# Attention scores built from key differences: what it does to an eight-batch fused kernel

## The chip, the cores and the metric

The kernel runs on one core of one Trainium2 chip. The metric is device time in microseconds (us) for one execution; lower is better. The kernel before takes 2194.76 us, the median of three runs that lie between 2194.64 and 2196.5 us.

## The reference, cut to what matters

The program is one transformer-like block over 8 batches. Each batch has 640 tokens (512 image tokens, made by a small contraction, and 128 text tokens) of width 256.

```
h = concat(einsum('bhid,oi,od->bho', x, weighted_sum, weight), txt)   # (8, 640, 256)
n = layernorm(h)
Q, K, V = n W_Q + b_Q, n W_K + b_K, n W_V + b_V                       # 16 heads of 64
h = h + softmax(Q K^T / 8) V  W_O + b_O
h = h + ffn(layernorm(h))      # 256 -> 768 -> 256, gated, with 16-bit activation and 4-bit weight rounding
```

Results must hold to nearly fp32 accuracy. So Q and K are each split into two fp16 parts (high and low), and a product of the two is made of three fp16 products: high by high, high by low, low by high.

## The kernel before, in words

Everything is written by hand: each engine has its own instruction list, and semaphores join them. No scheduler is involved, so the order in the code is the order on each engine.

The program has three stages. First the token contraction, the first layernorm and the weight preparation. Then attention: 64 slots, one for each batch b (8) and each pair of heads s (8 pairs; a slot is S = 8b + s). Last the feed-forward part, which needs a maximum over all batches and so can't overlap attention.

**A slot.** The scores of a slot are 10 units u: two halves of 320 queries by five key tiles j of 128 keys. A unit N = 10 S + u goes through this chain: `scores(N)` on TensorE (PE) fills one PSUM area of two banks (one for each head), `exponentials(N)` on ScalarE (ACT) reads it and writes `probs`, a ring of 10 buffers, `attend(N)` on PE multiplies with V, and GpSimd (POOL) adds the `probs` of the five key tiles for the softmax sums (four adds in each half, line L402). There is only one score area, so `scores(N + 1)` waits until `exponentials(N)` has read it (semaphore `prob_ready`).

Softmax needs a shift, minus the row's maximum. It is taken from the high parts alone, one slot ahead: ten `top_tile` products on PE (L506), each reduced by VectorE (DVE) in `maximum` (L998), joined by `to_unit` (L1002, L1007), transposed by `max_row` on PE (L495) and copied by ACT (`move_rows`, L740) to `nm_row`. In `scores` it is a fourth pass: `unit` times `nm_row` (L523). Each pass is two matmuls, one for each head, which use different halves of the array's rows and so run together.

**The PE list.** `pe_slot` runs five steps p = 0 to 4: `scores(2p)`, a top tile for the next slot, half a projection for slot S + 2 (p = 0, 1: Q; p = 2, 3: K; L485), a "small" job, at p = 4 also `max_row`, then `scores(2p + 1)`, a top tile, and the attends of older units. The small jobs share one PSUM bank. At p = 1 it is the softmax sum (L547); at p = 2 and, in even slots, at p = 4, tiles of V (L556). In other steps it is an output tile "O" (12 matmuls, L565; s, p = (0,0), (0,3), (1,3), (1,4), (2,0), (2,3), (3,0), (7,0), (7,3), (7,4)) or a transpose "L" of the second layernorm's result (L571; in s = 5 and 6). DVE empties an O tile (`add_output`, L1035), ACT the others. The next small job waits for that.

**Q and K parts.** When a projection is complete, ACT writes its high part (`hi_part`, L735) and DVE its low part (`lo_part`, L993). The next projection uses the same PSUM banks and waits for the low part (`proj_free`).

**Second layernorm.** When a batch's output is complete, in slot s = 3 of the next batch, DVE runs `normalise2` in one piece at p = 2: statistics of five tiles (L1042), a serial chain of small operations for 1/sqrt(var) (L931 to L949), and five tiles of normalising (L954). `maximum2` (L1048) follows at s = 4, p = 0.

Of the kernel before, what the change touches and what calls it, by code (L numbers as in the profile page):

```python
# [26 lines left out]
B = 8  # L27
T_IMG, T_TXT = 512, 128
T = T_IMG + T_TXT
TT = T // 128  # L30
# [15 lines left out]
RING = 10  # L46
# [24 lines left out]
def build(nc, xT, txt, ws, wb, wq, wk, wv, wo, bq, bk, bv, bo, w_up, w_gate, w_down, out):  # L71
    ctx = ExitStack()
    with ctx:
# [77 lines left out]
        a = [ab_at]  # L151
        QH, QL, KH, KL = ([place(f"{n}{i}", [128, T], F16, a) for i in range(SETS)] for n in ("QH", "QL", "KH", "KL"))
        nm_row = [place(f"nm_row{i}", [128, T], F16, a) for i in range(2)]
        v_part = [place(f"v_part{i}", [128, TT, 256], F32, a) for i in range(2)]
        probs = place("probs", [128, RING, 2, HT], F32, a)
# [3 lines left out]
        assert a[0] <= h_at  # L159
# [67 lines left out]
        q_hi_ready, k_hi_ready = sem("q_hi_ready"), sem("k_hi_ready")  # L227
        unit_zeroed, unit_ready, nmax_joined, nm_ready = sem("unit_zeroed"), sem("unit_ready"), sem("nmax_joined"), sem("nm_ready")
# [136 lines left out]
        def _(pool):  # L365
# [20 lines left out]
            pool.wait_ge(proj_full, 1)  # L386
            for S in range(SLOTS):
# [35 lines left out]
        def _(pe):  # L423
# [85 lines left out]
            def scores(N):  # L509
# [159 lines left out]
        def _(act):  # L669
# [62 lines left out]
            def hi_part(wi, S):  # L732
                dst, ready = ((QH, q_hi_ready), (KH, k_hi_ready))[wi]
                act.wait_ge(proj_full, n_proj[("Q", "K")[wi], S] + 1)
                fn(dst[S % SETS][:, :].rearrange("p (a n) -> p a n", a=2), proj[:, :, 0:HT], ACT.Identity,  # L735
                   bias=b_scaled[:, wi, S % PAIRS:S % PAIRS + 1]).then_inc(ready, 1)
# [58 lines left out]
            for S in range(2):  # L795
                for wi in range(2):
                    hi_part(wi, S)
                    if 2 * S + wi < 3:
                        small_read(("V", 0, 2 * S + wi))
            move_rows(0)  # L800
# [52 lines left out]
        def _(dve):  # L853
# [70 lines left out]

            def row_stats(n, last_moments, between=lambda: None):
# [5 lines left out]
                v.memset(rs[:, 2, :], 0.0)  # L931
                for j in range(TT):
                    ins = v.bn_aggr(bn2[:, j, :], bn6[:, j, :])
                link(ins)
                y, vh, t, u = (rs[:, i, :] for i in range(4))
                var = bn2[:, :, 1]
                link(v.tensor_scalar(u, var, LN_EPS, None, ALU.add))
                link(v.tensor_scalar(t.bitcast(U32), u.bitcast(U32), 1, None, ALU.logical_shift_right))

                v.tensor_scalar(vh, u, 0.5, None, ALU.mult)  # L940
                link(v.tensor_scalar(y.bitcast(I32), t.bitcast(I32), -1.0, 1597463007.0, ALU.mult, ALU.add))
                link(v.tensor_tensor(t, y, y, ALU.mult))
                link(v.tensor_tensor(t, t, vh, ALU.mult))
                link(v.tensor_scalar(t, t, -1.0, 1.5, ALU.mult, ALU.add))
                link(v.tensor_tensor(y, y, t, ALU.mult))
                for _ in range(2):
                    link(v.tensor_tensor(t, y, y, ALU.mult))
                    link(v.tensor_tensor(t, t, vh, ALU.mult))
                    link(v.scalar_tensor_tensor(y, t, 1.5, y, ALU.subtract, ALU.mult))  # L949
                assert link.n == NORM  # L950

            def normalise(dst, src, ready):
                for j in range(TT):
# [35 lines left out]
            def lo_part(wi, S):  # L989
                hi, lo, hi_ready = ((QH, QL, q_hi_ready), (KH, KL, k_hi_ready))[wi]  # L990
                two = lambda t: t[S % SETS][:, :].rearrange("p (a n) -> p a n", a=2)
                dve.wait_ge(hi_ready, S + 1)
                v.scalar_tensor_tensor(two(lo), proj[:, :, 0:HT], b_scaled[:, wi, S % PAIRS:S % PAIRS + 1], two(hi), ALU.add, ALU.subtract).then_inc(proj_free, 1)  # L993
# [43 lines left out]
            def normalise2(b):  # L1037
                if b:
                    dve.wait_ge(small_full, n_small["L", b - 1, TT - 1] + 1)
                dve.wait_ge(small_free, n_small["O", b, 1, TT - 1] + 1)  # L1040
                for i in range(TT):
                    ins = v.bn_stats(bn6[:, i, :], h2[:, i, :])  # L1042
# [216 lines left out]
```

## Time and profile before

| what | before |
|---|---|
| median of 3 runs | 2194.76 us |
| profiled execution | 2195.78 us, span 2194.1 us |
| mean granted TensorE clock over the span | 0.947 of full |
| PE busy | 1850.7 us (84%) |
| DVE busy | 1472.7 us (67%) |
| ACT busy | 1028.2 us (47%) |
| POOL busy | 858.6 us (39%) |
| chain that ended last, by engine | PE 51%, issue 16%, DVE 15%, ACT 10%, POOL 7% |

The profiled execution is 1.7 us longer than its own span and 1.0 us longer than the median. The span is the time from the first to the last instruction. "Issue" is time in which an engine waited for nothing that the profile shows. A share of busy time is an average over stages that differ, so the rows below are taken from stretches of the attention stage.

### The profile page before, as it was taken

To read this page: it belongs to the slowest core of one execution; us is meant where nothing else is said; L and a number is where in the kernel's file an instruction comes from. 1 tells how busy PE (TensorE), PEld (TensorE's weight loads), DVE (VectorE), ACT (ScalarE), POOL (GpSimd) and SP (SyncE) were. 2 spreads that over 40 slices of the span, in tenths; PEclk is the share of its full clock that TensorE was granted. 3 is DMA by queue.
4 is the path that set the end of the run, shared out by engine and by line. 5 is a ranking of instruction groups with operands and counts; after the bars stand their busy time and mean duration, and the time that the engine had idled before them with its cause. 6 is when DMAs were issued, how large, how long until landed. Compare 5 with 4: busy or idle time off the path is not lost.

```text
span 2194.1 us, 41595 instructions
## 1 busy us (share of the span) xinstructions
PE 1850.7 (84%) x15836; PEld 1074.6 (49%) x15836; DVE 1472.7 (67%) x2123; ACT 1028.2 (47%) x1568; POOL 858.6 (39%) x589
## 2 busy tenths in 40 slices
PE   7886999989998999899899989998998978885059
PEld 6773444544554455455445544554554436653048
DVE  5674666666667666766666676667667636598986
ACT  2222555445444544454454445444544523497920
POOL 0132555445454554454454545544544530032000
PEclk9997999999999999999999999999999998998579
DMA  7340000001000100010010001000100100033633
GB/s 282 119 145 25 13 15 17 13 13 37 18 15 13 37 13 15 15 39 13 13 37 18 14 13 37 14 15 16 39 13 13 38 12 12 24 150 133 219 116 124
DMA packets 68493, 105.86 MB, mean 48 GB/s; under 512 B 11248, under 2 KB 51824, under 8 KB 68336
## 3 DMA queue, kind: packets, MB, share of 16 engines
q1 hardware_dynamic: 56224, 85.43, 12.4%
q10 hardware_dynamic: 10704, 12.99, 1.7%
q0 software_dynamic: 1408, 5.24, 0.7%
q8 instruction: 110, 1.80, 0.3%
q14 instruction: 47, 0.39, 0.1%
HBM read 51.52 MB, written 31.46 MB: 38 GB/s over the span
## 4 chain that ended last, share of the span: by engine, by line
PE 51%; issue 16%; DVE 15%; ACT 10%; POOL 7%; ACTq 0%; SPq 0%; DVEq 0%; DMA 0%; POOLq 0%
PE ps L523 13%; PE ps L536 13%; PE ps L485 7%; POOL psum_p L402 7%; PE ps L565 5%; PE ps L662 4%; ACT probs L730 4%; PE ps L556 4%; PE ps L506 3%; DVE nmax L998 2%; DVE QL L993 2%; ACT QH L735 2%; PE ps L431 2%; DVE nmax_all L1002 2%; ACT gq L830 2%
## 5 line engine op out<-in xcount | busy, mean ns | idle before, releaser
L730 ACT ACTIVATE probs<-ps,sc 128x640 f32<-128x640 f32 x640 | 509.4, 796 | 803.5 <-PE ps L523 801.6
L998 DVE TENSOR_REDUCE nmax<-ps 128x2 f32<-128x640 f32 x640 | 524.0, 819 | 493.7 <-PE ps L506 492.8
L402 POOL TENSOR_TENSOR psum_p<-psum_p,probs 128x640 f32<-128x640 f32 x384 | 593.0, 1544 | 360.1 <-ACT probs L730 358.5
L536 PE MATMUL ps<-probs,v_part 128*64 128x320 f32 x2560 | 422.9, 452 | 0.0
L402 POOL TENSOR_TENSOR psum_p<-probs 128x640 f32<-128x640 f32 x128 | 197.0, 1539 | 457.6 <-ACT probs L730 457.6
L506 PE MATMUL ps<-KH,QH 64*128 64x320 f16 x1280 | 195.4, 302 | 60.9 <-DVE nmax L998 59.9
L536 PEld LDWEIGHTS ps<-probs,v_part 128*64 128x64 f32 x2560 | 157.2, 137 | 167.7 <-issue 89.1
L523 PE MATMUL ps<-QH,KH 64*128 64x320 f16 x1280 | 200.1, 309 | 11.8 <-ACT probs L730 6.8
L523 PE MATMUL ps<-QL,KH 64*128 64x320 f16 x1280 | 193.5, 299 | 0.0
L523 PE MATMUL ps<-nm_row,unit 64*128 64x320 f16 x1280 | 193.2, 298 | 0.2 <-ACT nm_row L740 0.2
L523 PE MATMUL ps<-QH,KL 64*128 64x320 f16 x1280 | 193.3, 299 | 0.0
L523 PEld LDWEIGHTS ps<-QH,KH 64*128 64x128 f16 x1280 | 61.5, 93 | 259.9 <-issue 128.8
L662 PE MATMUL ps<-down_hi,oh 128*128 128x256 f16 x240 | 66.4, 277 | 99.7 <-DVE ol L1207 99.7
L1012 DVE RECIPROCAL inv<-sums 128x320 f32<-128x320 f32 x64 | 137.1, 2143 | 6.6 <-ACT sums L762 6.6
L556 PE MATMUL ps<-wv_hi,X 128*128 128x256 f16 x640 | 121.5, 274 | 14.0 <-DVE h L1035 14.0
L485 PE MATMUL ps<-X,wk_hi 128*128 128x320 f16 x512 | 91.8, 302 | 47.7 <-DVE QL L993 47.7
L431 PE MATMUL ps<-w,xbuf 128*128 128x256 f32 x512 | 116.3, 388 | 16.1 <-DMA xbuf<-x_t 13.0
L431 PEld LDWEIGHTS ps<-w,xbuf 128*128 128x128 f32 x512 | 99.2, 195 | 31.0 <-issue 14.3
L506 PEld LDWEIGHTS ps<-KH,QH 64*128 64x128 f16 x1280 | 62.9, 95 | 92.8 <-DVE nmax L998 66.8
L565 PE MATMUL ps<-wo_hi,o_hi 128*128 128x256 f16 x320 | 88.6, 277 | 19.7 <-DVE h L1035 16.8
L485 PE MATMUL ps<-X,wq_hi 128*128 128x320 f16 x512 | 94.5, 308 | 1.0 <-DVE X L973 1.0
L565 PE MATMUL ps<-wo_lo,o_hi 128*128 128x256 f16 x320 | 88.4, 276 | 0.0
(179 smaller groups left out, 3061.5 us busy)
## 6 DMA issues: line engine op xcount, KB each, us to landing
inv_all<-inv SPq DMA_DIRECT2D x504, 40.0 KB, 1.9
xbuf<-x_t SPq DMA_DIRECT2D x32, 512.0 KB, 3.5
u_scratch<-ubuf SPq DMA_DIRECT2D x48, 320.0 KB, 2.2
uin<-u_scratch SPq DMA_DIRECT2D x30, 512.0 KB, 3.4
h_scratch<-h_all POOLq DMA_DIRECT2D x8, 640.0 KB, 3.9
h<-h_scratch SPq DMA_DIRECT2D x8, 640.0 KB, 4.3
h_scratch<-h SPq DMA_DIRECT2D x8, 640.0 KB, 3.5
hin<-h_scratch SPq DMA_DIRECT2D x10, 512.0 KB, 4.9
```

The source lines that it names most:

```text
L402: pool.tensor_tensor(dst, src, probs[:, N % RING, :, :], ALU.add).then_inc(sum_done, 1)
L431: last = mm(ps[:, i, 0:D], xbuf[i][:, k, d, :], w2[:, k, d, :], start=n == 0, stop=n == KT * DC - 1)
L485: last = mm(proj[:, half, 0:HT], lhs(wt, part), rhs(xp, part, half), start=n < 2, stop=n >= 10)
L506: last = mm(peak[:, h, :], QH[S % SETS][rows, t * 128:(t + 1) * 128], KH[S % SETS][rows, half * HT:(half + 1) * HT], start=True, stop=True)
L523: last = mm(score[:, h, :], lhs[rows, :], rhs[rows, :], start=n == 0, stop=n == 3)
L536: last = mm(av[64 * h:64 * h + 64, :], v_part[S // 2 % 2][:, j, c:c + 64], probs[:, N % RING, h, :], start=j == 0, stop=j == TT - 1)
L556: last = mm(small[:, (j % 2) * 256:(j % 2) * 256 + 256], X[:, at_x:at_x + 128], wt[:, k, c * 256:(c + 1) * 256], start=n == 0, stop=n == 5)
L565: last = mm(small[:, 0:D], ot[:, p, i * 128:(i + 1) * 128], wt[:, p, :], start=n == 0, stop=n == 11)
L662: last = mm(ps[:, 4 * k + j, 0:D], ot[k][:, f, j * 128:(j + 1) * 128], wt[:, f * D:(f + 1) * D], start=m == 0, stop=m == 3 * FT - 1)
L730: fn(probs[:, N % RING, :, :], score, ACT.Exp, scale=S_SCORE).then_inc(prob_ready, 1)
L998: v.tensor_reduce(nmax[:, half, 2 * t:2 * t + 2], peak, op=ALU.max, axis=AX.X, negate=True).then_inc(top_free, 1)
L1012: v.reciprocal(inv[:, :], sums[:, :]).then_inc(inverted, 1)
```

## The change

The three parts of the change all lie in the attention stage.

1. **Key differences.** For key tile 0 of a half, `scores` is as before, with four passes. For key tiles 1 to 4 it doesn't start a new sum in PSUM. The area still holds k(j-1)·q - max, and the three passes add (k(j) - k(j-1))·q to it, which gives k(j)·q - max. The shift pass isn't needed again. For this K must exist as a difference: ACT writes K once more in fp32 (`k32`), POOL subtracts neighbouring tiles (`delta`: `dk`, 512 columns), ACT rounds `dk` to fp16 (`delta_high`: `dk_hi`), and POOL subtracts again for the low part (`delta_low`, into columns 128 and on of `KL`). DVE's part of KL shrinks from 640 columns to 128. `proj_free` for K is now given by the copy to `k32`. The ring of `probs` shrinks from 10 to 8 buffers to make room.
2. **Orders inside a half step.** ACT does `hi_part` before the exponentials of the second unit, not after. DVE does `lo_part` and `add_output` before the second maximum, not after.
3. **Second layernorm in pieces.** `normalise2` is spread over ten steps, from s = 1, p = 4 to s = 4, p = 2, and `maximum2` moves to s = 4, p = 4.

The core of the diff:

```diff
-RING = 10
+RING = 8
...
+            def delta(S):
+                pool.wait_ge(proj_free, n_proj["K", S] + 1)
+                pool.wait_ge(dk_lo_ready, S)
+                pool.tensor_tensor(dk[:, :], k32[:, 128:T], k32[:, 0:DK], ALU.subtract).then_inc(dk_ready, 1)
+
+            def delta_low(S):
+                pool.wait_ge(dk_hi_ready, S + 1)
+                pool.tensor_tensor(KL[S % SETS][:, 128:T], dk[:, :], dk_hi[S % 2][:, :], ALU.subtract).then_inc(dk_lo_ready, 1)
...
                     if j == 0:
+                        if S + 1 < SLOTS:
+                            (delta_low if half else delta)(S + 1)
                         continue
...
-                    pe.wait_ge(proj_free, n_proj["K", S] + 1)
+                    pe.wait_ge(proj_free, n_proj["Q", S] + 1)
+                    pe.wait_ge(k_lo_ready, S + 1)
+                if u == 1:
+                    pe.wait_ge(dk_lo_ready, S + 1)
...
-                for n, (lhs, rhs) in enumerate(((KH[k][:, keys], QH[k][:, queries]), (KH[k][:, keys], QL[k][:, queries]),
-                                                (KL[k][:, keys], QH[k][:, queries]), (unit[:, :], nm_row[S % 2][:, queries]))):
+                hi = dk_hi[S % 2][:, (j - 1) * 128:j * 128] if j else KH[k][:, keys]
+                passes = [(hi, QH[k][:, queries]), (hi, QL[k][:, queries]), (KL[k][:, keys], QH[k][:, queries])]
+                if j == 0:
+                    passes.append((unit[:, :], nm_row[S % 2][:, queries]))
+                for n, (lhs, rhs) in enumerate(passes):
...
-                        last = mm(score[:, h, :], lhs[rows, :], rhs[rows, :], start=n == 0, stop=n == 3)
+                        last = mm(score[:, h, :], lhs[rows, :], rhs[rows, :], start=j == 0 and n == 0, stop=n == len(passes) - 1,
+                                  skip_group_check=j > 0)
...
+                if wi:
+                    act.wait_ge(dk_ready, S)
+                    act.wait_ge(k_lo_ready, S)
+                    fn(two(k32), proj[:, :, 0:HT], ACT.Identity, bias=bias).then_inc(proj_free, 1)
+
+            def delta_high(S):
+                act.wait_ge(dk_ready, S + 1)
+                fn(dk_hi[S % 2][:, :], dk[:, :], ACT.Copy).then_inc(dk_hi_ready, 1)
...
-                    exponentials(N + 1)
                     if p == 1 and S + 2 < SLOTS:
                         hi_part(0, S + 2)
                     if p == 3 and S + 2 < SLOTS:
                         hi_part(1, S + 2)
+                    exponentials(N + 1)
                     if p == 4 and S + 1 < SLOTS:
                         move_rows(S + 1)
+                    if p == 0 and S + 1 < SLOTS:
+                        delta_high(S + 1)
...
+            def second_norm(b, s, p):
+
+                if (s, p) in ((1, 4), (2, 0), (2, 3), (3, 0), (3, 1)):
+                    moments2(b, ((1, 4), (2, 0), (2, 3), (3, 0), (3, 1)).index((s, p)))
+                if (s, p) == (3, 1):
+                    row_moments(link2[b])
+                if (s, p) == (3, 2):
+                    first_step(link2[b])
+                if (s, p) == (3, 4):
+                    next_steps(link2[b])
+                if s == 4 and p < 3:
+                    normalise2(b, ((0, 1), (2,), (3, 4))[p])
+                if (s, p) == (4, 4):
+                    maximum2(b)
```

On ACT, a stretch of one slot before (S = 3 from p = 0 on). `L730` are the exponentials, `L747` saves a finished output half, `L735` the high parts, `L762` the softmax sums, `L767` V, `L740` the shift row:

```order
L730 ACTIVATE probs<-ps,sc 128x640 x3
L747 ACTIVATE o_raw_128<-ps 128x320
L730 ACTIVATE probs<-ps,sc 128x640
L735 ACTIVATE QH_111<-ps,b_scaled 128x640
L762 ACTIVATE sums<-ps 128x320
L730 ACTIVATE probs<-ps,sc 128x640 x2
L767 ACTIVATE v_part_124<-ps 128x512
L730 ACTIVATE probs<-ps,sc 128x640 x2
L735 ACTIVATE KH_117<-ps,b_scaled 128x640
L730 ACTIVATE probs<-ps,sc 128x640
```

The same stretch after, where the exponentials are `L756`, `L767` is `k32` (`k_110`) and `L771` is `dk_hi`:

```order
L756 ACTIVATE probs<-ps,sc 128x640 x2
L771 ACTIVATE dk_hi_113<-dk 128x512
L756 ACTIVATE probs<-ps,sc 128x640
L782 ACTIVATE o_raw_132<-ps 128x320
L763 ACTIVATE QH_115<-ps,b_scaled 128x640
L756 ACTIVATE probs<-ps,sc 128x640
L797 ACTIVATE sums<-ps 128x320
L756 ACTIVATE probs<-ps,sc 128x640 x2
L802 ACTIVATE v_part_128<-ps 128x512
L756 ACTIVATE probs<-ps,sc 128x640
L763 ACTIVATE KH_121<-ps,b_scaled 128x640
L767 ACTIVATE k_110<-ps,b_scaled 128x640
L756 ACTIVATE probs<-ps,sc 128x640 x2
```

The high parts now stand ahead of one exponential each, and two operations are new in a slot.

On DVE, one slot before, from the last maximum of p = 0 on (`L998` maxima, `L993` low parts, `L1012` the reciprocal of the sums, `L1002` and `L1007` the shift, `L1023` the scaled output):

```order
L998 TENSOR_REDUCE nmax<-ps 128x2 x3
L993 SCALAR_TENSOR_TENSOR QL_114<-ps,b_scaled,QH_111 128x640
L998 TENSOR_REDUCE nmax<-ps 128x2
L1012 RECIPROCAL inv<-sums 128x320
L998 TENSOR_REDUCE nmax<-ps 128x2 x3
L1002 TENSOR_TENSOR nmax_all<-nmax 128x10
L1007 TENSOR_SCALAR nm_cols<-nmax_all 128x10
L993 SCALAR_TENSOR_TENSOR KL_120<-ps,b_scaled,KH_117 128x640
L998 TENSOR_REDUCE nmax<-ps 128x2
L1023 TENSOR_TENSOR o_norm<-o_raw_128,inv_all 128x640
```

And after:

```order
L1052 TENSOR_REDUCE nmax<-ps 128x2 x2
L1042 SCALAR_TENSOR_TENSOR QL_118<-ps,b_scaled,QH_115 128x640
L1052 TENSOR_REDUCE nmax<-ps 128x2 x2
L1066 RECIPROCAL inv<-sums 128x320
L1052 TENSOR_REDUCE nmax<-ps 128x2 x2
L1047 TENSOR_TENSOR KL_124<-k_110,KH_121 128x128
L1052 TENSOR_REDUCE nmax<-ps 128x2
L1056 TENSOR_TENSOR nmax_all<-nmax 128x10
L1061 TENSOR_SCALAR nm_cols<-nmax_all 128x10
L1052 TENSOR_REDUCE nmax<-ps 128x2
L1077 TENSOR_TENSOR o_norm<-o_raw_132,inv_all 128x640
```

Each low part moved ahead by one maximum, and KL became a short operation that reads `k32` instead of PSUM.

## Rows read from the trace of the kernel before

**Rows 1.** Busy time by stretch: two batches of attention, feed-forward.

```profile
core 0: us, PE busy (x) PEld busy (x) DVE busy (x) ACT busy (x) POOL busy (x), PEclk, DMA share, GB/s
...
784.60:985.60 201.00, 181.99 (x1670) 96.91 (x1668) 132.77 (x178) 97.46 (x154) 98.58 (x64) 0.97 0.08 21
...
1815.00:2194.00 379.00, 249.38 (x1877) 183.01 (x1876) 297.30 (x373) 206.04 (x257) 36.62 (x52) 0.85 0.33 112
```

**Rows 2.** Waits, 400 to 1600 us: total us, times, longest.

```profile
ACT probs L730 <- PE ps L523: 616.6, 382, 9.5
...
PE ps L506 <- DVE nmax L998: 42.6, 7, 7.1
...
PE ps L485 <- DVE QL L993: 36.1, 48, 0.8
...
PE ps L565 <- DVE h L1035: 12.0, 12, 1.0
...
PE ps L495 <- DVE KL L993: 6.1, 6, 1.0
...
PE ps L523 <- ACT probs L730: 2.2, 7, 0.4
```

**Rows 3.** Timeline, 805 to 808 us: start, duration, engine, line.

```profile
805.17 1.54 POOL L402 TENSOR_TENSOR psum_p<-psum_p,probs 128x640 f32<-128x640 f32 x1 [1.48 <-ACT probs L730]
805.29 1.44 DVE L1002 TENSOR_TENSOR nmax_all<-nmax 128x10 f32<-128x10 f32 x1
...
805.55 0.31 PE L523 MATMUL ps<-QH,KH 64*128 64x320 f16 x2
...
805.97 0.30 PE L523 MATMUL ps<-nm_row,unit 64*128 64x320 f16 x2
...
806.10 0.30 PE L506 MATMUL ps<-KH,QH 64*128 64x320 f16 x2
...
806.84 0.48 DVE L1035 SCALAR_TENSOR_TENSOR h<-ps,sc,h 128x256 f32<-128x256 f32 x1
...
807.38 0.28 PE L556 MATMUL ps<-wv_hi,X 128*128 128x256 f16 x1 [0.98 <-DVE h L1035]
```

**Rows 4.** Timeline, 816 to 822 us, steps 1 and 2 of a slot.

```profile
816.51 0.72 PE L485 MATMUL ps<-X,wq_hi 128*128 128x320 f16 x4
...
817.06 0.43 PE L485 MATMUL ps<-X,wq_lo 128*128 128x320 f16 x2
...
819.56 0.79 ACT L735 ACTIVATE QH<-ps,b_scaled 128x640 f16<-128x640 f32 x1
...
820.23 0.44 ACT L762 ACTIVATE sums<-ps 128x320 f32<-128x320 f32 x1
820.27 0.30 PE L506 MATMUL ps<-KH,QH 64*128 64x320 f16 x2
820.38 0.88 DVE L993 SCALAR_TENSOR_TENSOR QL<-ps,b_scaled,QH 128x640 f16<-128x640 f32 x1 [0.55 <-ACT QH L735]
...
821.32 0.72 PE L485 MATMUL ps<-X,wk_hi 128*128 128x320 f16 x4 [0.75 <-DVE QL L993]
```

**Rows 5.** Timeline of DVE in a slot with the second layernorm.

```profile
876.02 1.72 DVE L1042 BATCH_NORM_STATS2 bn<-h 128x6 f32<-128x256 f32 x5
...
878.25 1.22 DVE L937 TENSOR_SCALAR rs<-bn 128x5 f32<-128x5 f32 x1
...
881.28 0.17 DVE L942 TENSOR_TENSOR rs<-rs 128x5 f32<-128x5 f32 x1
```

**Rows 6.** Timeline of PE in the same slot.

```profile
885.76 0.45 PE L506 MATMUL ps<-KH,QH 64*128 64x320 f16 x2 [7.06 <-DVE nmax L998]
...
888.48 0.45 PE L523 MATMUL ps<-QH,KH 64*128 64x320 f16 x2
...
891.57 0.30 PE L506 MATMUL ps<-KH,QH 64*128 64x320 f16 x2
```

**Rows 7.** The same slot in stretches of 2 us (columns as in Rows 1).

```profile
878.00:880.00 2.00, 0.70 (x9) 0.29 (x8) 1.90 (x7) 1.26 (x2) 1.83 (x2) 1.00 0.28 71
...
886.00:888.00 2.00, 2.00 (x10) 0.77 (x8) 1.68 (x4) 0.00 (x0) 0.00 (x0) 0.50 0.00 0
```

**Rows 8.** By line: times run, duration ns least/median/most, first and last start.

```profile
L1002 DVE TENSOR_TENSOR nmax_all<-nmax x64: 169/1442/1507, 192.4 to 1756.2; 128x10 f32<-128x10 f32 x64
...
L381 POOL TENSOR_TENSOR h_all<-h_all,bo_row x8: 2878/2888/2896, 89.9 to 168.5; 128x1280 f32 x8
```

More of the change, by code:

```diff
@@ L151, in build @@
         a = [ab_at]
+        DK = T - 128
+        k32 = place("k32", [128, T], F32, a)
+        dk = place("dk", [128, DK], F32, a)
+        dk_hi = [place(f"dk_hi{i}", [128, DK], F16, a) for i in range(2)]
         QH, QL, KH, KL = ([place(f"{n}{i}", [128, T], F16, a) for i in range(SETS)] for n in ("QH", "QL", "KH", "KL"))
@@ L923, in _, with row_moments, first_step, next_steps @@
             NORM = 2 + 3 + 4 + 3 + 3
+            y, vh, t, u = (rs[:, i, :] for i in range(4))
+            def row_moments(link):
+                v.memset(rs[:, 2, :], 0.0)
+                for j in range(TT):
+                    ins = v.bn_aggr(bn2[:, j, :], bn6[:, j, :])
+                link(ins)
+                link(v.tensor_scalar(u, bn2[:, :, 1], LN_EPS, None, ALU.add))
+                link(v.tensor_scalar(t.bitcast(U32), u.bitcast(U32), 1, None, ALU.logical_shift_right))
+                v.tensor_scalar(vh, u, 0.5, None, ALU.mult)
+                link(v.tensor_scalar(y.bitcast(I32), t.bitcast(I32), -1.0, 1597463007.0, ALU.mult, ALU.add))
+            def first_step(link):
+                link(v.tensor_tensor(t, y, y, ALU.mult))
+                link(v.tensor_tensor(t, t, vh, ALU.mult))
+                link(v.tensor_scalar(t, t, -1.0, 1.5, ALU.mult, ALU.add))
+                link(v.tensor_tensor(y, y, t, ALU.mult))
+            def next_steps(link):
+                for _ in range(2):
+                    link(v.tensor_tensor(t, y, y, ALU.mult))
+                    link(v.tensor_tensor(t, t, vh, ALU.mult))
+                    link(v.scalar_tensor_tensor(y, t, 1.5, y, ALU.subtract, ALU.mult))
+                assert link.n == NORM
             def row_stats(n, last_moments, between=lambda: None):
@@ L930, in row_stats, with normalise @@
                 dve.wait_ge(norm_chain, NORM * n + 1)
[L931 to L953, printed above, removed]
+                row_moments(link)
+                first_step(link)
+                next_steps(link)
+            def normalise(dst, src, ready, tiles=range(TT)):
+                for j in tiles:
                     v.tensor_scalar(dst[:, j, :], src(j), bn2[:, j, 0:1], rs[:, 0, j:j + 1], ALU.subtract, ALU.mult).then_inc(ready, 1)
@@ L989, in lo_part @@
             def lo_part(wi, S):
[L990 to L993, printed above, removed]
+                k = S % SETS
+                two = lambda t: t.rearrange("p (a n) -> p a n", a=2)
+                if wi == 0:
+                    dve.wait_ge(q_hi_ready, S + 1)
+                    v.scalar_tensor_tensor(two(QL[k][:, :]), proj[:, :, 0:HT], b_scaled[:, 0, S % PAIRS:S % PAIRS + 1], two(QH[k][:, :]),
+                                           ALU.add, ALU.subtract).then_inc(proj_free, 1)
+                else:
+                    dve.wait_ge(k_hi_ready, S + 1)
+                    dve.wait_ge(proj_free, n_proj["K", S] + 1)
+                    v.tensor_tensor(KL[k][:, 0:128], k32[:, 0:128], KH[k][:, 0:128], ALU.subtract).then_inc(k_lo_ready, 1)
             def maximum(S, i):
@@ L1035, in add_output, with moments2, normalise2 @@
                 v.scalar_tensor_tensor(h2[:, i, :], small[:, 0:D], S_OUT, h2[:, i, :], ALU.mult, ALU.add).then_inc(small_free, 1)
-            def normalise2(b):
-                if b:
-                    dve.wait_ge(small_full, n_small["L", b - 1, TT - 1] + 1)
-                dve.wait_ge(small_free, n_small["O", b, 1, TT - 1] + 1)
-                for i in range(TT):
-                    ins = v.bn_stats(bn6[:, i, :], h2[:, i, :])
-                row_stats(B + b, ins)
-                normalise(xn2, lambda j: h2[:, j, :], xn2_ready)
+            link2 = [Ready(dve, norm_chain, NORM * (B + b)) for b in range(B)]
+            def moments2(b, i):
+                dve.wait_ge(small_free, n_small["O", b, 1, i] + 1)
+                ins = v.bn_stats(bn6[:, i, :], h2[:, i, :])
+                if i == TT - 1:
+                    link2[b](ins)
+            def normalise2(b, tiles):
+                if b and 0 in tiles:
+                    dve.wait_ge(small_full, n_small["L", b - 1, TT - 1] + 1)
+                normalise(xn2, lambda j: h2[:, j, :], xn2_ready, tiles)
             def maximum2(b):
@@ L1058, in dve_slot @@
                         o_low(S - 2)
+                    if p == 1 and S + 2 < SLOTS:
+                        lo_part(0, S + 2)
                     if p == 2 and S:
                         invert_sums(S - 1)
+                    if p == 3 and S + 2 < SLOTS:
+                        lo_part(1, S + 2)
                     if p == 4 and S:
                         scale_output(S - 1)
+                    if outs[p]:
+                        add_output(*outs[p])
                     if top_use(S, p, 1):
```

32 lines of the change are left out of this document (18 added, 14 removed).

## The prediction

> **What bounds the kernel now.** I first read the busy time by stretch. In two hundred microseconds of attention (one batch) PE is busy for 182 of 201 us, DVE for 133, ACT for 97 and POOL for 99 [rows 1]. So PE's own list bounds attention, and its 19 us of idle time per batch are the second thing to look at. The feed-forward part has DVE ahead of PE and isn't touched.
>
> The table of waits names these idle times [rows 2]. Between 400 and 1600 us, six batches, PE waited 42.6 us for the maximum L998 (7 times, once per batch, about 7 us), 36.1 us for the low part of Q (48 times, every slot), 12.0 us for the emptied output tile ahead of the next O, with a like row for V (12 times each), and 6.1 us for KL ahead of `max_row`. For the exponentials it waited 2.2 us in all: ACT is off PE's path, although it is late in its own turn (616.6 us of ACT's idle time is waiting for scores).
>
> **Part 1, the shift pass.** A unit with four passes starts at 805.55 and its last pass at 805.97, and the next group comes 0.13 later [rows 3]. So a pass costs about 0.135 us of PE's list. 8 of 10 units in each of 64 slots lose it: 512 × 0.135 = 69 us. What follows in PE's list doesn't wait for anything that got later with it: after a unit's last pass PE has a top tile and either half a projection or attends to do, which is more than the 0.8 us of an exponential in most steps (hence only 2.2 us of waits [rows 2]). This slack doesn't shrink, since it lies behind the scores. I take 69 us; the bounds are 69 and 0 (if each unit waited for its exponential instead).
>
> The cost is new work elsewhere. ACT gets `k32`, of the same shape as the high part, 0.79 us [rows 4], and `dk_hi`, 512 columns, at most as much: 1.5 us on 12. DVE's KL falls from 0.88 us to perhaps 0.2. POOL gets two operations on 512 columns. Nearest rows: 640 columns in 1.54 us [rows 3], 1280 in 2.89 us [rows 8], so 1.2 us each, 2.4 per slot on 12.3. They stand at j = 0 of each half, where POOL has no add to do and waits for an exponential anyway. With 15 us of work in a slot of 22, POOL keeps up, so the ring of 8 doesn't bind either. Worst case: an fp16 output doubles `delta_low`; POOL then has 16 us, still hidden. Cost 0, as long as POOL's slot is shorter than PE's.
>
> **Part 2, the orders.** At step 1 the high part of Q could start when the projection's last matmul ends, 817.49 (817.06 + 0.43). It started at 819.56, behind an exponential; QL ran 820.38 to 821.26, and the K projection began at 821.32 where PE had issued its last work at 820.27 [rows 4]. Without the wait it would have begun about 0.23 after that, at 820.50, so the stall is 0.82 us. With the high part ahead of the exponential, QL ends about 1.7 us after 817.5, at 819.2, before PE can want it, even with PE's list shorter. 62 slots × 0.82 = 51 us. The lower bound: QL is still 0.3 late, 32 us; the upper is the whole 51.
>
> For the O tiles: DVE's `add_output` stood behind the maximum and the blocked L1002 and started at 806.84; the next small job began at 807.38 instead of 806.33 [rows 3], 1.05 us. Four of these per batch from the second on and one in the first, 29 in all: 30 us. Now the add comes ahead of the maximum and is done before the step ends.
>
> What it costs: at step 3 ACT does KH and `k32` ahead of the exponential of unit 7. The projection's start to its end is 0.98, KH starts a `k32` 0.67 later (819.56 to 820.23 is the spacing of two ACT operations [rows 4]), and that frees ACT 0.67 later again, 2.3 us after the projection's start. Unit 7 without a small job ahead is ready at 1.65. So the exponential is 0.7 late, and PE, which has a top tile and two attends (1.45 us) against 1.0 + 0.7, stalls 0.3. With an O tile at step 3 the copies hide under it. Moreover `add_output` at p = 4 pushes the second maximum back by 0.5, of which some 0.3 reaches PE. Together about 1 us per batch and a little in the first: 9 us lost; bounds 0 and 25 (0.4 in each slot).
>
> **Part 3, the layernorm.** DVE starts it at 876.02 and PE's next top tile, held up by `top_free`, starts at 885.76 after 7.06 us of idling [rows 5, 6]. In it the granted clock falls to 0.50, its level of 1.2 GHz, and PE has run at that level for the 5.8 us from 885.76 to 891.57 [rows 6, 7]. At full clock this work would take about half, so I add 2.5 us: 9.6 us per batch, 7 batches, 67 us in all. In pieces, each piece makes the next maximum late. The first (one `bn_stats` at a fifth of 1.72 us, the aggregates, and two operations of the kind that took 1.22 us [rows 5]) is 2.5 us, of which about 2 reach PE; the second, four links at 0.2 (0.17 and the wait) is 0.8, the third six links, 1.2. Either may also wait for a POOL add (below). I put 4.5 us for the sum, with bounds of 1 and 9.6. No stall among them is near 7 us, so the clock should stay up. Gain: 7 × 5.1 = 36 us, bounds 0 and 60. At the tail four `bn_stats` run between the last output tiles: 1.3 us.
>
> **The sum.** 69 + 51 + 30 + 36 - 9 + 1 = 178 us. From the profiled execution's 2195.8 us this gives 2018, from the median, which is 1.0 lower, 2017. I say 2017.
>
> **DVE and POOL collide.** L1002 joins ten numbers. It takes 0.169 us at best and 1.442 in the median [rows 8]; it started at 805.29, just behind a POOL add of 805.17, and both ended at 806.7 [rows 3]. So DVE operations of this kind wait out a POOL operation, and the change gives POOL 20% more work in a slot 10% shorter, DVE a new operation with two SBUF inputs (KL), and puts the layernorm's links among POOL's adds. The Trainium skill, "SBUF — State Buffer", section "Who interferes with whom", says that VectorE and GpSimd share one pair of ports as an exclusive lock, and that a VectorE instruction with two SBUF inputs blocks fully against a GpSimd one that reads SBUF. The trace agrees in L1002 (1.44 against 0.17). By that rule each link of the layernorm could pay up to one POOL add, and the gain of part 3 would go (2017 + 36 = 2053); by the trace, where L942 took 0.17 while POOL was idle [rows 5], it is undecided.
>
> **Rivals.**
> - *The collisions land on PE.* The layernorm in pieces gains nothing (36 us lost) and a late maximum costs PE 0.35 in each slot (22): 2017 + 58 = 2075. For it: the 1.44 above. Against: DVE is busy for 133 of 201 us, and a late maximum has two steps of slack.
> - *Exponentials take the place of the pass.* Each unit waits for the one before, so the 69 us are lost: 2086. For it: there is one score area. Against: 2.2 us of such waits in 1200.
> - *All stalls go.* The layernorm hides fully (67 instead of 36) and the 9 us don't appear: 2017 - 40 = 1977. For it: a DVE at 66%; if each piece falls where a maximum has slack.
> - *Slower, POOL becomes the bound.* POOL's list in a slot is 8 × 1.54 = 12.3 us plus the two differences. If those held it so long that the list passed PE's present slot of about 25 us (201 / 8), that is, over 6.4 us each, exponentials would wait for the ring of 8 and PE for them. At 7 us each a slot is 26.3 and the kernel 2195 + 64 × 1.2, about 2270. Against: 1.2 us by the nearest rows; nothing shows a factor of five.
>
> **How the numbers follow.** Forecast 0.64, collisions 0.14, exponentials 0.06, all stalls gone 0.13, slower 0.03. The forecast's own spread is 1995 to 2045 (part 3 at its ends, the new stalls at 25). To leave at most 2 in 10 out I reach to 1985 below and 2062 above. Faster by over 0.2% (4.4 us, about what can be told from no change): 0.96; within it 0.01; slower 0.03.
>
> **What would show it.** In the profile after: the row of the shift pass x256 where it was x1280 (two matmuls in 2 units of each of 64 slots); PE busy in a batch down by 9 us and the batch at about 178 us; no row "PE waits for QL" and none for the emptied tile; `k32` near 0.79 and `dk` near 1.2; the granted clock at 1.00 through the layernorm slots, with the longest wait of PE for a maximum under 3 us. A new row of PE waiting for an exponential, some 0.3 us once or twice a slot, would be the cost named above. Wrong would be: long waits of ACT for POOL (`sum_done`), a PE wait for a maximum in every slot, or `o_norm` and KL at over 1.5 us in the mean.

## The result, and the profile after

| | before | after |
|---|---|---|
| time, median of 4 runs each | 2194.7 us | 2050.1 us (2046.3 to 2059.2) |
| ratio, 95% interval | | 0.935 (0.932 to 0.938) |
| profiled execution, span | 2195.8, 2194.1 us | 2059.2, 2057.5 us |
| attention's end (the next `all_reduce` on POOL starts) | 1815.1 us | 1665.4 us |

The forecast was 2017, so the change brought 145 us where 178 were expected. The time lies in the range of 1985 to 2062, 33 us above the forecast. The profiled execution is the slowest of its four, for a reason outside the change (last point below).

Busy time by stretch in the profile after: batch 3 (the same one as in [rows 1]), batch 2, and the time after attention. Columns: us, then PE, PEld, DVE, ACT, POOL busy with instruction counts, granted clock, DMA share, GB/s.

```profile
733.69:913.78 180.09, 171.91 (x1542) 90.35 (x1540) 137.30 (x179) 108.88 (x171) 117.85 (x80) 1.00 0.08 23
...
552.16:733.69 181.53, 173.25 (x1542) 90.82 (x1540) 137.54 (x179) 108.86 (x170) 117.76 (x80) 0.99 0.08 23
...
1665.40:2057.50 392.10, 250.10 (x1876) 183.38 (x1876) 297.36 (x373) 205.51 (x257) 36.56 (x52) 0.84 0.32 108
```

Against [rows 1], batch 3 went from 201.0 to 180.1 us: PE has 10.1 us less to do and idles for 8.2 us instead of 19.0. In batch 2, where the granted clock fell once more (last section), PE has 8.7 us less to do (forecast 9). POOL has 19 us more (19.2 forecast: 8 times 2.4), ACT 11, DVE 4.5.

The passes with `nm_row`, after and before: times, busy us, mean ns.

```profile
L548 PE MATMUL ps<-nm_row,unit 64*128 64x320 f16 x256 | 38.5, 297 | 0.0
...
L523 PE MATMUL ps<-nm_row,unit 64*128 64x320 f16 x1280 | 193.2, 298 | 0.2 <-ACT nm_row L740 0.2
```

The waits of the profile after, 400 to 1500 us: total us, times, longest.

```profile
ACT probs L756 <- PE ps L548: 419.1, 415, 4.7
...
DVE KL L1047 <- ACT k L767: 71.8, 43, 1.7
...
DVE QL L1042 <- ACT QH L763: 45.3, 49, 1.1
PE ps L525 <- DVE nmax L1052: 32.2, 30, 1.8
...
PE ps L548 <- ACT probs L756: 7.5, 29, 0.4
PE ps L514 <- DVE nm_cols L1061: 6.6, 12, 0.7
```

These are the successors of [rows 2]. PE's rows for QL (36.1 us before) and for the emptied O tile (12.0 and 12.0) are gone. The 7 us wait for a maximum has become 30 short ones, the longest 1.8. A wait for `nm_cols` ahead of `max_row` stands where the one for KL stood, and the wait for the exponential grew from 2.2 us (7 times) to 7.5 (29 times, 0.4 at most).

By line in the profile after: times run, duration ns least/median/most.

```profile
L767 ACT ACTIVATE k<-ps,b_scaled x64: 786/787/788, 176.2 to 1589.4; 128x640 f32<-128x640 f32 x64
...
L771 ACT ACTIVATE dk_hi<-dk x64: 618/620/629, 178.5 to 1598.4; 128x512 f16<-128x512 f32 x64
...
L396 POOL TENSOR_TENSOR dk<-k x64: 1259/1270/1274, 177.2 to 1596.3; 128x512 f32<-128x512 f32 x64
...
L400 POOL TENSOR_TENSOR KL<-dk,dk_hi x64: 1152/1161/1165, 179.2 to 1605.9; 128x512 f16<-128x512 f32 x64
...
L1056 DVE TENSOR_TENSOR nmax_all<-nmax x64: 169/1166/1415, 189.9 to 1609.3; 128x10 f32<-128x10 f32 x64
```

The prices of the new work were near: 0.79 for `k32`, 1.27 and 1.16 for POOL's two, 0.29 for KL where 0.2 was put, and the fp16 output cost nothing extra. What was wrong is what their places cost.

### The profile page after: what moved, and what is told of

The parts are those of the page before. It is cut to its first block, busy times and chain, and to the rows that moved or that the text cites. A ratio compares the mean times of both kernels' runs of the same rounds, so it can differ in the third digit from the quotient of the medians.

```text
span 2057.5 us, 40076 instructions
## 1 busy us (share of the span) xinstructions
PE 1781.8 (87%) x14812; PEld 1025.6 (50%) x14812; DVE 1504.7 (73%) x2123; ACT 1117.4 (54%) x1696; POOL 1010.6 (49%) x717
## 4 chain that ended last, share of the span: by engine, by line
PE 60%; issue 16%; DVE 10%; ACT 9%; POOL 4%; SPq 0%; ACTq 0%; DMA 0%; DVEq 0%; POOLq 0%
PE ps L548 14%; PE ps L562 13%; PE ps L504 10%; PE ps L591 5%; ACT probs L756 4%; PE ps L582 4%; PE ps L688 4%; PE ps L525 4%; POOL psum_p L421 3%; PE ps L450 2%; DVE nmax L1052 2%; PE ps L573 2%; ACT gq L869 2%; ACT ubuf L851 1%; DVE inv L1066 1%
## 5 line engine op out<-in xcount | busy, mean ns | idle before, releaser
L756 ACT ACTIVATE probs<-ps,sc 128x640 f32<-128x640 f32 x640 | 508.7, 795 | 543.1 <-PE ps L548 542.9
L548 PE MATMUL ps<-QH,dk_hi 64*128 64x320 f16 x1024 | 159.7, 308 | 18.2 <-ACT probs L756 13.8
L548 PEld LDWEIGHTS ps<-QH,dk_hi 64*128 64x128 f16 x1024 | 49.8, 93 | 221.7 <-ACT probs L756 111.5
L548 PE MATMUL ps<-QL,dk_hi 64*128 64x320 f16 x1024 | 154.6, 298 | 0.0
L1042 DVE SCALAR_TENSOR_TENSOR QL<-ps,b_scaled,QH 128x640 f16<-128x640 f32 x64 | 56.5, 883 | 65.4 <-ACT QH L763 65.4
L1077 DVE TENSOR_TENSOR o_norm<-o_raw,inv_all 128x640 f32<-128x640 f32 x63 | 99.7, 1582 | 6.3 <-DMA inv_all<-inv 3.3
```

The lines of the kernel that those rows point to most:

```text
L756: fn(probs[:, N % RING, :, :], score, ACT.Exp, scale=S_SCORE).then_inc(prob_ready, 1)
```

## The experiments

Each ran in three rounds beside the kernel before, in three groups. The kernel before had a median of 2196.5 us beside diff_only, orders_only, norm_whole and orders_old, 2195.1 beside k_late, copy_added, no_chain and pool_free, and 2195.0 beside norm_pool and both (2194.7 beside the kernel after). So a difference of two runs of different groups is uncertain by some 2 us more than their own spread.

**A slot** is measured from one `nm_row` copy of ACT to the next in the timeline (the chain that closes a slot on PE and ACT); it comes out the same to 0.02 us in most batches. In the first batch (no O tiles, no second layernorm):

| slots 0 to 6 of batch 0 | us |
|---|---|
| before | 21.95 21.79 22.44 22.17 22.45 22.16 22.45 |
| diff_only | 22.62 20.39 21.59 20.86 21.59 20.85 21.60 |
| orders_only | 21.75 20.32 21.76 20.69 21.76 20.69 21.76 |
| copy_added | 22.60 20.99 22.39 21.36 22.38 21.37 22.39 |
| norm_whole and after | 22.67 20.22 21.03 20.70 21.03 20.69 21.03 |
| k_late | 19.82 19.49 20.68 19.80 20.83 19.94 20.70 |

The two slots in which the second layernorm stands (s = 3 and 4), the median of batches 1 to 4:

| | slot 3 | slot 4 |
|---|---|---|
| norm_whole | 29.3 | 21.1 |
| after | 23.9 | 25.2 (23.6 in batch 3) |
| pool_free | 22.5 | 21.9 |
| norm_pool | 21.9 | 21.6 |
| no_chain | 21.5 | 21.0 |

**diff_only: part 1 alone.** The kernel after with the old orders on ACT and DVE and the layernorm in one piece:

```diff
+                    exponentials(N + 1)
                     if p == 1 and S + 2 < SLOTS:
                         hi_part(0, S + 2)
                     if p == 3 and S + 2 < SLOTS:
                         hi_part(1, S + 2)
-                    exponentials(N + 1)
```

> Part 1 alone: key differences and the ring of 8, with the orders on ACT and DVE and the layernorm as before. If the shift pass is worth what its rows say (512 passes of 0.135 us) and the new operations hide, the time is 2195 - 69 = 2126, at most 10 us above that for k32 standing between KH and the next user of the projection banks. If units now wait for the exponential before them, the gain is under 35 us (over 2160) and PE's wait for the exponentials grows from 2 us to tens of us.

Measured: 2146.4 us, ratio 0.977 (0.976 to 0.979), between the two values expected. Part 1 is worth 50 us and not 69. PE's row for QL, in 400 to 1500 us:

```profile
PE ps L504 <- DVE QL L1042: 39.9, 45, 0.9
```

In the kernel before it is 32.3 us (43 times) in the same stretch. All waits of PE add up to 120.0 us there against 105.2 before, which is 2.6 us more in each batch, or about the 20 us that are missing. With the old orders the copies stand behind the exponential, so this isn't the cost of the place that copy_added measures below. Which new operation lengthens these waits wasn't separated.

**orders_only: part 2 alone**, on the kernel before (the diff above the other way round, and DVE's `add_output`, `lo_part` ahead of the second maximum).

> Part 2 alone, on the kernel before: high parts ahead of the second exponential, low parts and the emptied tile ahead of the second maximum. If the stall of 0.82 us for QL (62 slots) and of 1.05 us for the emptied tile (29 times) are what it takes away, the time is 2195 - 81 = 2114, and both rows are gone from PE's waits. If another wait stands right behind them (the maximum that is now later), the gain is under 50 us: over 2145, with a new row of PE waiting for L998's maximum in each slot.

Measured: 2111.9 us, ratio 0.962 (0.960 to 0.963), 85 us faster. Here the step was right: 81 were expected. The waits for QL and for the emptied tile aren't in its trace, and PE's for the exponential are 2.9 us in 1200.

**norm_whole: parts 1 and 2**, the layernorm in one piece:

```diff
-                if (s, p) in ((1, 4), (2, 0), (2, 3), (3, 0), (3, 1)):
-                    moments2(b, ((1, 4), (2, 0), (2, 3), (3, 0), (3, 1)).index((s, p)))
-                if (s, p) == (3, 1):
+                if (s, p) == (3, 2):
+                    for i in range(TT):
+                        moments2(b, i)
                     row_moments(link2[b])
-                if (s, p) == (3, 2):
                     first_step(link2[b])
...
+                    normalise2(b, range(TT))
+                if (s, p) == (4, 0):
                     maximum2(b)
```

> The kernel after with the second layernorm in one piece again at s = 3, p = 2 (parts 1 and 2 alone). The prediction put 36 us on part 3, so it gives 2050 + 36 = 2086. Read from the slots in the two traces, the pieces save only 1 to 3 us per batch, 7 to 20 in all, which gives 2057 to 2070. In its trace slot 3 should be long (29 to 31 us) and slot 4 as short as an undisturbed one (21 us).

Measured: 2062.7 us, ratio 0.940 (0.938 to 0.941), as read from the slots. Parts 1 and 2 add up: alone they brought 50.1 and 84.6, 134.7 in all, and together 133.8. On top of part 2, part 1 brings 49.1. The pieces of the layernorm bring 12.6 us, where 36 were expected.

**orders_old: parts 1 and 3**, the old orders.

> The kernel after with the orders on ACT and DVE as before (parts 1 and 3 alone). If the parts add up, this costs the 81 us of part 2 less the new stall of 0.45 us in some 35 slots (16 us): 2050 + 65 = 2115. If they overlap (the layernorm's pieces hide the same waits), it is under 2095.

Measured: 2148.0 us, ratio 0.979 (0.976 to 0.981). This missed both values: without the new orders the pieces bring nothing at all over diff_only (2146.4), so the orders are worth 98 us on top of the other two, not 65. In the median of batches 1 to 4 the pieces take 4.6 us off slot 3 (30.3 in diff_only, 25.7 here) and put 5.0 on slot 4 (21.8 and 26.8). In slot 4, PE's waits for maxima reach 3.6 us, where they are 1.8 with the new orders.

**copy_added: what the copy costs by its place.** orders_only with an ACT copy of K behind KH, KL waiting for it, and a ring of 8; no differences, all four passes.

```diff
+                if wi:
+                    act.wait_ge(k_copied, S)
+                    fn(k_copy[:, :].rearrange("p (a n) -> p a n", a=2), proj[:, :, 0:HT], ACT.Identity,
+                       bias=b_scaled[:, wi, S % PAIRS:S % PAIRS + 1]).then_inc(k_copied, 1)
...
                 dve.wait_ge(hi_ready, S + 1)
+                if wi:
+                    dve.wait_ge(k_copied, S + 1)
```

> Part 2 alone (2112 us) plus one ACT operation per slot: a copy of K to fp32 behind KH, which DVE's low part of K waits for; no differences, four passes in every unit, a ring of 8. Theory: the place of k32 costs 20 us or more, with KL at its full 0.88 us behind it up to 35: 2132 to 2147. Rival (the copy hides, as the prediction had it for most slots): 2112 to 2118.

Measured: 2127.6 us (2125.1 to 2138.4), ratio 0.970 (0.966 to 0.974), 15.7 over orders_only; by the two ratios it is 18. The value lies below the theory's 2132 and well above the rival's 2118. By the slots it is 0.5 to 0.75 in most slots without an O tile at step 3 (up to 1.2 in slot 4, and none in slot 3 of the batches with a layernorm), 0 in slots with an O tile at step 3, and 0.86 in the first slot, 16.2 in all. With the new orders the removed passes then bring 49 + 16 = 65, near the 69, if the copy costs the same beside the differences, which this run can't show.

PE waits for maxima here, in 400 to 1500 us, and in orders_only:

```profile
PE ps L508 <- DVE nmax L1006: 50.9, 26, 7.1
...
PE ps L506 <- DVE nmax L998: 42.9, 7, 7.1
```

The 19 waits more are short ones, at the end of slots 4 to 6: KL, at its full 0.88 us and behind the copy, holds up the maxima.

In the kernel with the differences the place can be read in the timeline, where KL is short. orders_only, steps 3 and 4 of slot 3 of batch 0: start, duration, engine, line, in brackets the idle time before it.

```profile
277.25 0.72 PE L485 MATMUL ps<-X,wk_hi 128*128 128x320 f16 x4
...
278.28 0.79 ACT L735 ACTIVATE KH<-ps,b_scaled 128x640 f16<-128x640 f32 x1 [0.26 <-PE ps L485]
...
278.97 0.79 ACT L730 ACTIVATE probs<-ps,sc 128x640 f32<-128x640 f32 x1
279.11 0.88 DVE L993 SCALAR_TENSOR_TENSOR KL<-ps,b_scaled,KH 128x640 f16<-128x640 f32 x1 [0.92 <-ACT KH L735]
...
281.77 0.44 PE L495 MATMUL ps<-ident,nm_cols 128*128 128x128 f16 x5 [0.59 <-DVE nm_cols L1007]
```

norm_whole, the same place:

```profile
280.81 0.72 PE L504 MATMUL ps<-X,wk_hi 128*128 128x320 f16 x4
...
281.83 0.79 ACT L763 ACTIVATE KH<-ps,b_scaled 128x640 f16<-128x640 f32 x1 [0.26 <-PE ps L504]
...
282.53 0.79 ACT L767 ACTIVATE k<-ps,b_scaled 128x640 f32<-128x640 f32 x1
283.20 0.80 ACT L756 ACTIVATE probs<-ps,sc 128x640 f32<-128x640 f32 x1
283.42 0.29 DVE L1047 TENSOR_TENSOR KL<-k,KH 128x128 f16<-128x128 f32 x1 [1.67 <-ACT k L767]
283.63 0.82 DVE L1052 TENSOR_REDUCE nmax<-ps 128x2 f32<-128x640 f32 x1
284.06 0.31 PE L548 MATMUL ps<-QH,dk_hi 64*128 64x320 f16 x2 [0.38 <-ACT probs L756]
...
284.48 1.16 DVE L1056 TENSOR_TENSOR nmax_all<-nmax 128x10 f32<-128x10 f32 x1
...
286.01 0.44 PE L514 MATMUL ps<-ident,nm_cols 128*128 128x128 f16 x5 [1.10 <-DVE nm_cols L1061]
```

From the K projection to `max_row` it is 4.52 us in orders_only and 5.20 with the copy, although PE has fewer passes to do. The copy sits in a chain: it pushes the exponential of unit 7 (PE idles 0.38), and DVE's KL, in front of the maximum, waits for it 1.67 us. The maximum, `to_unit` and `max_row` follow, and there PE idles 1.10 us instead of 0.59. I had priced the first of these and not the second.

**k_late: the copies behind the exponential**, DVE's KL behind `to_unit`.

```diff
                         hi_part(0, S + 2)
+                    exponentials(N + 1)
                     if p == 3 and S + 2 < SLOTS:
                         hi_part(1, S + 2)
-                    exponentials(N + 1)
```

> The kernel after with KH and k32 behind the exponential of unit 7 on ACT, and DVE's short KL behind to_unit. Theory: the 20 us that part 1 is short of its 69 us (50 measured) are the copies KH and k32 standing ahead of the exponential and of the second maximum at step 3; then this gives back most of them, 2050 - 15 to 20 = 2030 to 2035. Rival: the passes themselves are worth less than 0.135 us or hide behind the exponentials everywhere; then nothing changes (2047 to 2053).

Measured: 2055.6 us, ratio 0.936 (0.932 to 0.940). A miss in the total, above both values, though the first batch gained 6 us as reckoned (table). In the later batches it was lost again: slots 0 and 2 took 23.38 instead of 23.20, slot 6 22.09 instead of 21.28, slot 4 up to 27.0. In slots 5 and 6 the copies now stand ahead of the "L" read on ACT, and PE waits for that read (`X`, L806) 0.5 us each in 12 places where the profile after has no such wait. In slot 4 the waits for maxima grew (41.6 us in 400 to 1500, the longest 3.6, against 32.2 and 1.8); which of the two moved orders did that wasn't separated.

**no_chain: what the layernorm's serial chain costs.** The kernel after without the small operations from the aggregates to 1/sqrt(var) in attention.

```diff
                 if (s, p) == (3, 1):
-                    row_moments(link2[b])
-                if (s, p) == (3, 2):
-                    first_step(link2[b])
-                if (s, p) == (3, 4):
-                    next_steps(link2[b])
+                    dve.sem_inc(norm_chain, NORM - 1)
```

> The kernel after without the serial chain of the second layernorm inside attention (the aggregates and the steps for 1/sqrt(var) are left out; statistics, normalising and the maximum stay). If the chain's three pieces are what costs 6 us per batch in slots 3 and 4, at least 4 us per batch go: 2050 - 28 = 2022 or less. If the cost is in the other pieces, under 10 us go.

Measured: 2003.8 us, ratio 0.912 (0.910 to 0.915). The chain costs 46 us, 6.6 in each of seven batches by the times and 6.1 by the slots, and without it the late maxima are gone. The row of 32.2 us shrinks to this, in 400 to 1500 us:

```profile
PE ps L525 <- DVE nmax L1052: 0.3, 1, 0.3
```

Some 8 of the 46 us are the clock's (last section). The granted clock of this trace, third number from the right, is 1.00 in the mean from 400 to 1590 us:

```profile
400.00:1590.00 1190.00, 1158.59 (x10424) 609.85 (x10422) 880.85 (x1060) 738.00 (x1148) 800.24 (x546) 1.00 0.09 24
```

**pool_free: is it DVE's work or its meetings with POOL?** POOL's adds cut to 8 of 320 columns in slots 3 and 4, so most of the softmax sum is left out there.

```diff
+                    few = slice(0, 8) if S % PAIRS in (3, 4) else slice(0, HT)
```

> The kernel after with POOL's adds in slots 3 and 4 of each batch cut to 8 columns of 320 (most of the softmax sum is left out there). DVE's small operations in these slots then don't meet a POOL add of 1.54 us. If the meetings are the larger part of what the layernorm's pieces cost PE, slots 3 and 4 lose at least 3 us per batch of which the layernorm counts most: 2050 - 21 to 30 = 2020 to 2029. If the number of links in the chain is what costs, under 8 us go.

Measured: 2016.5 us, ratio 0.918 (0.915 to 0.921), 34 us faster and a little under the 2020 to 2029 expected; slots 3 and 4 lose 4.7 us per batch of the 6.6. The longest wait for a maximum in 400 to 1500 us is 0.8 us, and the mean granted clock from 400 to 1590 us is 1.00: without the meetings it didn't fall. Not all of it belongs to the chain: slot 3 of the first batch, which has no layernorm, also went from 20.69 to 19.83.

The trace after shows the meetings. DVE in slots 3 and 4 of batch 1:

```profile
449.63 0.34 DVE L971 TENSOR_SCALAR rs<-bn 128x5 f32<-128x5 f32 x1
450.00 0.17 DVE L972 TENSOR_SCALAR rs<-rs 128x5 uint32<-128x5 uint32 x1
450.20 1.44 DVE L974 TENSOR_SCALAR rs<-rs 128x5 f32<-128x5 f32 x1
...
455.42 0.17 DVE L979 TENSOR_TENSOR rs<-rs 128x5 f32<-128x5 f32 x1
455.61 1.55 DVE L980 TENSOR_SCALAR rs<-rs 128x5 f32<-128x5 f32 x1
...
461.30 2.16 DVE L1077 TENSOR_TENSOR o_norm<-o_raw,inv_all 128x640 f32<-128x640 f32 x1
...
464.91 1.19 DVE L986 TENSOR_TENSOR rs<-rs 128x5 f32<-128x5 f32 x1
...
466.94 0.82 DVE L1052 TENSOR_REDUCE nmax<-ps 128x2 f32<-128x640 f32 x1
```

POOL at the same time:

```profile
448.40 3.22 POOL L421 TENSOR_TENSOR psum_p<-psum_p,probs 128x640 f32<-128x640 f32 x2 [0.71 <-ACT probs L756]
...
455.60 1.53 POOL L421 TENSOR_TENSOR psum_p<-probs 128x640 f32<-128x640 f32 x1 [2.87 <-ACT probs L756]
...
461.24 3.62 POOL L421 TENSOR_TENSOR psum_p<-psum_p,probs 128x640 f32<-128x640 f32 x2 [0.81 <-ACT probs L756]
464.82 1.26 POOL L396 TENSOR_TENSOR dk<-k 128x512 f32<-128x512 f32 x1
```

The first POOL row joins two adds, 448.40 to 449.94 and 450.08 to 451.62. Operations on five f32 numbers per row (L971, L974, L980, L986) that started while one of POOL's ran ended with it: 449.97 and 449.94, 451.64 and 451.62, 457.16 and 457.13, 466.10 and 466.08. L972 took 0.17: it started at 450.00, between the two adds. The five aggregates ahead of L971 took 0.15 to 0.17 us each beside the first add, so not every small operation waits. The 14 small operations after the aggregates take 6.8 us in this batch; at 0.17 each they would be 2.4. The Trainium skill, "SBUF — State Buffer", section "Who interferes with whom", names both kinds: instructions with two SBUF inputs, and `tensor_scalar`, which can enter a mode that takes the shared ports. The trace agrees for L986, with two inputs (1.19 against 0.16 later in the chain), and for L974 and L980, each with one (1.44 and 1.55).

**norm_pool: the chain moved to POOL.** There the links stand in line with the adds instead of behind them.

```diff
+            def rsqrt_rows(b):
+                link = Ready(pool, rs_chain, 14 * b)
+                y, vh, t, u = (rs[:, i, :] for i in range(4))
+                pool.wait_ge(agg_ready, b + 1)
...
+                link(pool.tensor_scalar(u, bn2[:, :, 1], LN_EPS, None, ALU.add))
+                pool.tensor_scalar(vh, u, 0.5, None, ALU.mult)
+                link(pool.tensor_scalar(y.bitcast(I32), u.bitcast(I32), -0.5, 1597463007.0, ALU.mult, ALU.add))
+                for n in range(3):
+                    link(pool.tensor_tensor(t, y, y, ALU.mult))
...
+                        if half and S % PAIRS == 3 and S > PAIRS:
+                            rsqrt_rows(S // PAIRS - 1)
```

> The changed kernel with the second layernorm's serial chain (15 linked steps on five numbers per row, down to 1/sqrt(var)) moved from DVE to POOL, at the middle of slot 3 of each batch; DVE keeps the moments. In no_chain, where it was left out, the time fell by 46 us; in pool_free, where POOL's adds were left out beside it, by 34. Theory (what reaches PE is DVE's waiting behind POOL inside the chain, and the fall of the clock that it brings): on POOL the links stand in line with POOL's own adds and DVE's maxima don't wait for them, so nearly all of the 46 comes back: 2004 to 2015, slots 3 and 4 at about 21.6 and 21.2 us instead of 23.9 and 25.3. What it may cost is POOL's own slot: 15 links of 0.1 to 0.3 us with their waits, 3 to 5 us on a list of about 15 in a slot of 21, for one slot in eight; that fits. Rival: the short operations are dear on POOL (1 us each), the list of adds gets 10 us late, the ring of 8 binds and PE waits for exponentials: no better than 2045.

Measured: 2012.6 us (2009.1 to 2015.2), ratio 0.916 (0.913 to 0.918), as expected. POOL in slot 3 of batch 1, the first and the last link and the add behind them:

```profile
453.12 0.28 POOL L409 TENSOR_SCALAR rs<-bn 128x5 f32<-128x5 f32 x1
...
457.21 0.19 POOL L416 TENSOR_TENSOR rs<-rs 128x5 f32<-128x5 f32 x1
457.65 1.53 POOL L440 TENSOR_TENSOR psum_p<-probs 128x640 f32<-128x640 f32 x1 [0.24 <-POOL rs L416]
```

The whole chain takes 4.3 us there (453.12 to 457.40), and ACT has no wait for the ring. What the chain costs now lands on the differences behind it: ACT waits for `dk` 10.7 us in six batches, 3.0 at most, which may be much of the 0.4 and 0.6 us that slots 3 and 4 still have over no_chain; that last step wasn't tried.

**both: norm_pool, and K's copies late only where that costs nothing.**

```diff
+        def late_k(S):
+            use = small_use(S, 3)
+            return not (use and use[0] == "O")
```

> norm_pool, and K's two copies behind the exponential of unit 7 (with KL's first tile behind to_unit) only in slots whose step 3 has no output tile, with the small read ahead of them; in slots with an O tile at step 3 the order of the changed kernel stays. In k_late the first batch gained 6 us (slots of 19.5 to 20.8 instead of 20.7 to 21.0) and the others lost as much as they gained, by the L read behind the copies in slot 4 and 0.18 in each O slot. Theory (those two losses are what hid the gain): this form keeps the first and avoids the second: 8 to 14 us under norm_pool, that is 1992 to 2006. Rival (PE's list catches up with something else in batches 1 to 7 whatever the order, so only the first batch gains): 4 to 6 us under norm_pool.

Measured: 2001.9 us (1999.4 to 2006.2), ratio 0.912 (0.910 to 0.914), 10.7 under norm_pool. By the slots the first batch gives 6.0 us and each of the others 0.7 to 1.7. So the total is as the theory has it, but about half of it lies in the first batch, where the rival put all. It beats the kernel after by 48 us (2.4%) and the kernel before by 193.

## Why the prediction was right, and where it missed

- **Shift pass, 69 us: nearly right.** The passes with `nm_row` are x256 where they were x1280, and PE's busy time per batch fell by 8.7 to 10.1. No run has the passes back beside the differences; part 1's 49 on top of part 2 and copy_added's 16 make 65.
- **"Cost 0" of part 1: failed.** The step asked whether POOL keeps up (it does) and gave for ACT only its busy time, 1.5 us on 12. At its place the copy is in the chain K projection, copy, KL, maximum, `to_unit`, `max_row`. With the new orders it costs 16 us by copy_added, and 20 by 69 - 49. The 9 us that part 2 charged were meant for a part of this, the late exponential; the waits ahead of `max_row` and for maxima that the copy holds up weren't in it. The cost did stay inside that step's bound of 0.4 a slot, 25 us. With the old orders part 1 falls short by 19 as well, through longer waits that the sum had none of (diff_only).
- **Orders, 51 + 30: right.** 85 measured against 81.
- **Layernorm, 36 us: the mechanism right, both terms mis-sized.** The piece's price was put at 9.6. In norm_whole slots 3 and 4 take 29.3 + 21.1 - (21.5 + 21.0) = 7.9 us more than with no chain, 8.1 in the mean of seven batches. In pieces it is 6.6, and 6.1 in the mean, instead of 4.5. The means differ by 2.0, 14 us in all, where the times give 12.6. The pieces' price is the collision, which was named and then left out of the links' 0.2 us each, and the clock's fall, 1.2 us per batch in the mean.
- **"No stall among them is near 7 us, so the clock should stay up": failed.** PE idles at most 1.82 us now, and in most batches the clock falls all the same (below).
- **Rivals.** The collisions were the truer story for part 3: without the chain PE waits 0.3 us for maxima in 1100. They didn't cost PE in every slot, although `o_norm`, one of the two rows named as a sign of them, did rise to 1.58 us in the mean (1.04 before). The 2053 in the paragraph on collisions is near 2050 by chance: it has part 3 at nothing and part 1 whole, and the runs show part 3 at 13 and part 1 20 short. The exponentials cost 7.5 us of waits in 1100, far from 69. All stalls gone, and POOL as the bound, didn't come.
- **The forecast's own spread, 1995 to 2045: too narrow.** The 2050 lies outside it. Its own terms reach further: part 3 at nothing alone gives 2053, and with the new stalls at 25 it is 2069. The stated range held because it was widened for the rivals.
- **The sum.** Against 178, part 3 lacks 23, part 1 20, of which 9 were priced, and part 2 gave 4 more; that is 30 of the 33 us. 85, 49 and 13 add up to the whole only because each was measured on top of the one before. Parts 1 and 2 are independent (134.7 and 133.8), orders and pieces are not: with the old orders the pieces bring -2 us instead of 13, which the prediction didn't see. The tail's 1 us wasn't tried by itself.

## What to carry to other kernels

Price an added operation at its place in its engine's list, and not by the engine's busy share: name what stands behind it and who waits for that. Here small serial operations on VectorE cost up to a whole GpSimd operation each (1.55 us against 0.17) when they met one; put such a chain on GpSimd itself when it has the time. Breaking a long stall in pieces gave less than its length here, since each piece brought its own late result.

## What was unexpected in the hardware

**The clock fell after 1.8 us of idling, and not always.** PE in slot 4 of batch 2, then of batch 3, of the profile after:

```profile
649.30 0.31 PE L525 MATMUL ps<-KH,QH 64*128 64x320 f16 x2 [1.82 <-DVE nmax L1052]
649.54 2.73 PE L562 MATMUL ps<-probs,v_part 128*64 128x320 f32 x10
...
830.83 0.31 PE L525 MATMUL ps<-KH,QH 64*128 64x320 f16 x2 [1.82 <-DVE nmax L1052]
831.07 1.84 PE L562 MATMUL ps<-probs,v_part 128*64 128x320 f32 x12
```

The same place in stretches of 2 us (columns as above, the clock is the third number from the right):

```profile
650.00:652.00 2.00, 2.00 (x10) 0.90 (x8) 1.99 (x4) 0.00 (x0) 0.00 (x0) 0.50 0.00 0
...
832.00:834.00 2.00, 2.00 (x20) 0.93 (x17) 1.92 (x5) 0.54 (x1) 0.00 (x0) 1.00 0.00 0
```

The idle time is the same to 0.01 us. In batch 2 the granted clock is then 0.50, the level of 1.2 GHz, and in batch 3 it stays at 1.00. It fell in five of the seven batches, and such a slot is 1.6 us longer (25.27 against 23.64), so it cost some 8 us. In no_chain and pool_free, where the 1.82 us are gone, the mean from 400 to 1590 us is 1.00. What decides whether it falls after the same 1.82 us I can't say from these runs.

**The time after attention varies by itself.** From that `all_reduce` at attention's end to the end of the span it took 379.0 us before and 392.1 after, with the same instructions. The excess is in the stage that reads `u_scratch` back: 90.9 us between two `all_reduce` against 78.3, 78 to 83 in all other kernels. The page after has the transfer's median time to landing as the last number:

```profile
uin<-u_scratch SPq DMA_DIRECT2D x30, 512.0 KB, 4.4
```

It is 3.4 in the page before and 3.4 to 3.7 in the ten others. No part of the change touches these transfers, and the other three executions of the kernel after are 8 to 13 us shorter, so I put it down to that execution. Why it happened isn't known.
